# Two graph layers in one kernel: on VectorE, a step's one-hot places and masked rows are written ahead of the next block's compare

## The chip, the cores and the metric

The kernel runs on one core of one Trainium2 chip. The metric is the device time of one execution in microseconds; lower is better. Engine names are those of the profile: PE is TensorE (PEld its weight loads), DVE is VectorE, ACT is ScalarE, POOL is GpSimd, SP is the engine that issues most transfers.

## The reference, cut to what matters

Two message-passing layers run one after the other over 12,500 nodes with 16 features and 400,000 edges sorted by target, each followed by an added input and a layer norm. The change touches the first layer only:

```python
A = edge_emb[edge_type].reshape(-1, 16, 16)        # one of 8 matrices per edge
msg = jnp.einsum('emh,eh->em', A, features[edge_src])
m = jax.ops.segment_sum(msg, edge_dst, num_segments=n_nodes)
...                                                # a GRU cell with m and features
x = layernorm(x + h_new)
x = layernorm(x + sheaf_layer(x))                  # the second layer
```

## The kernel before

A first stage sorts the edges: each of the 128 partitions holds a list of 3,125 edges, which is cut into 25 tiles of 128 slots. A list reaches only 128 target nodes, so a target is a place within the list's window. Source nodes are cut into 98 blocks of 128.

The first layer (functions `window_pool`, `window_sync`, `window_act`, `window_pe`, `window_dve`) does two things at once, in 100 steps `it = 4*t + q` (t a tile, q one of four groups of 32 lists):

- **Expanding source blocks.** For block n, SP writes a table of which slot of each list wants which row (`write_places`, L824 and L825), then broadcasts it to all partitions as `A_RB` (L834, 2 MB) with the block's rows `A_XB` (L835). DVE compares `A_RB` with the lane number and so makes one-hot matrices in place (`transposed`, L1007). PE multiplies them with the rows (`source_rows`, L921), ACT copies the results to `A_ZS` (L876), POOL scatters them to the DRAM tensor `zx` (L802). ACT also sums the one-hots for the node degrees in four pieces (`degrees`, L882). `A_RB` has two buffers: the broadcast of block n waits on SP for `degrees` of block n-2.
- **Summing messages.** For step it, DVE writes one-hot target places `A_W` (`places`, L1013), the type masks `A_MK` (L1020) and the rows masked by type `A_XM` (`by_type`, three operations of L1026) from the tile `A_X` that SP loaded from `zx` (L841). PE multiplies `A_W` with `A_XM`: 96 matmuls into two banks in turn, 12 to a bank (`type_sums`, L943). ACT copies each bank to `A_GS` (L896, eight copies a step). PE counts edges per place (L951) and, one step later, multiplies `A_GS` by the edge matrices (`messages`, L959). DVE adds these sums up (`add_sums`, L1033 and L1035).

LEAD is 10: step it works on the messages of step it, the `source_rows` and `degrees` of block it+10, the compare of block it+11 and the broadcast of block it+12. The blocks below 11 are handled in a preamble. Each engine has its own program with its own order; they meet at semaphores. In the steps with expansion (it below 88) the orders are:

- PE: `source_rows(it+10)`, a transpose of block it+12's places (L929), `messages(it-1)`, `type_sums(it)`, `place_counts(it)`.
- ACT: the eight copies of `source_rows(it+10)`, a copy of the places (L868), `degrees(it+10)`, the eight copies of `type_sums(it)`.
- SP: the write and broadcast of block it+12, then the tile of step it+2.

The steps with expansion are 21 turns of a loop of four steps (L770) and four steps written out; 12 steps without expansion follow. `hold` (L245) waits on a semaphore and counts once on another one. `add_sums(it-1)` waits for `messages(it-1)`; `place_counts(it)` waits for `add_sums(it-1)`; `places(it)` waits for `place_counts(it-2)`.

Of the kernel before, what the change touches and what calls it, by code (L numbers as in the profile page):

```python
# [92 lines left out]
def edge_network(nc, x, src, dst, etype, edge_emb, w_ih, w_hh, b_ih, b_hh, W1, b1, W2, b2, out):  # L93
# [28 lines left out]
    with ctx:  # L122
# [120 lines left out]
        def hold(eng, semaphore, value):  # L243

            eng.wait_ge(semaphore, value)  # L245
            eng.sem_inc(gate, 1)
# [313 lines left out]
        with ExitStack() as ph:  # L560
# [48 lines left out]
            with nc.Block() as block:  # L609
# [171 lines left out]
                def known(t, k):  # L781

                    return not isinstance(t, int) or QUADS * t + k < BUCKETS
# [210 lines left out]
                def window_dve(dve):  # L994
                    def run_places(t, k):

                        u = k % 2
                        dve.wait_ge(f[f"sr{u}"], 16 * (2 * t + k // 2 + 1))
                        hold(dve, f[f"relw{u}"], 32 * (2 * t + k // 2 + 1))
                        if not isinstance(t, int) or QUADS * t + k > 1:  # L1000
                            hold(dve, f["r_ps"], QUADS * t + k - 1)
                        nc.vector.tensor_scalar(arelE[:, u, :], aSR[:, u, :], boff[:, bass.ds(QUADS * t + k, 1)], None, ALU.subtract).then_inc(f["rel"], 1)

                    def transposed(n, u, rb):

                        dve.wait_ge(f[f"rb{u}"], 16 * rb)
                        nc.vector.tensor_scalar(aRB[:, u, :], aRB[:, u, :], lane[:, 0:1], None, ALU.is_equal).then_inc(f["oht"], 1)  # L1007

                    def places(it, y):

                        rel = arelL[:, bass.ds(it, 1), :].rearrange("p o (j i) -> p (o j) i", i=2)
                        hold(dve, f["d_ps"], it + 1)
                        nc.vector.tensor_tensor(aW[:, y, :, :, :], iota2[:, :, :].unsqueeze(1).to_broadcast([P, KT // 2, P, 2]), rel.unsqueeze(2).to_broadcast([P, KT // 2, P, 2]), ALU.is_equal)  # L1013
                        dve.drain().then_inc(f["w"], 1)

                    def by_type(it, t, q):

                        y = q % 2
                        typ = atypL[:, bass.ds(it, 1), :].rearrange("p o k -> p (o k)")
                        nc.vector.tensor_tensor(aMK[:, :, :, :], iota2[:, 0:TYPES, :].unsqueeze(1).to_broadcast([P, KT, TYPES, 2]), typ.unsqueeze(2).unsqueeze(3).to_broadcast([P, KT, TYPES, 2]), ALU.is_equal)  # L1020
                        dve.drain()
                        dve.wait_ge(f[f"tile{y}"], 16 * (2 * t + q // 2 + 1))
                        for i in range(3):
                            part = aX[:, y, :, D * i:D * (i + 1)].rearrange("p k (h i) -> p k h i", i=2).unsqueeze(2).to_broadcast([P, KT, TYPES, D // 2, 2])
                            mask = aMK[:, :, :, :].unsqueeze(3).to_broadcast([P, KT, TYPES, D // 2, 2])
                            nc.vector.tensor_tensor(aXM[:, y, i, :, :, :].rearrange("p k t (h i) -> p k t h i", i=2), part, mask, ALU.mult)  # L1026
                        dve.drain().then_inc(f["xm"], 1)  # L1027

                    def add_sums(it, q):

                        hold(dve, f["d_ps"], it + 3)
                        hold(dve, f["y_ps"], it + 3)
                        nc.vector.tensor_tensor(aCnt[:, KT * q:KT * (q + 1)], banks[5][:, 0:KT], aCnt[:, KT * q:KT * (q + 1)], ALU.add)  # L1033
                        for h in range(2):
                            nc.vector.tensor_tensor(aWT[:, q, h, :], banks[4 + 2 * h][:, :], aWT[:, q, h, :], ALU.add)  # L1035
                        dve.drain().then_inc(f["added"], 1)

                    def step(it, t, q, expand):
                        if expand:
                            if known(t, q + LEAD + 1):  # L1040
                                transposed(it + LEAD + 1, (q + 1) % 2, 2 * t + (q + LEAD + 1) // 2 + 1)
                            if known(t, q + LEAD + 3):
                                run_places(t, q + LEAD + 3)
                        places(it, q % 2)
                        by_type(it, t, q)
                        add_sums(it - 1, (q - 1) % QUADS)

                    dve.sem_inc(f["rel"], 2)
# [26 lines left out]
                    for n in range(LEAD + 1):  # L1075
                        transposed(n, n % 2, n // 2 + 1)
                        run_places(0, n + 2)
                    steps(dve, step)
                    add_sums(ITERS - 1, QUADS - 1)
                    nc.vector.tensor_reduce(deg[:, :], adeg[:, :, :].rearrange("p h n -> p n h"), AX.X, ALU.add)  # L1080
# [991 lines left out]
```

## Time and profile before

| | us |
|---|---|
| median of 3 runs (lowest, highest) | 6642.59 (6635.51, 6645.47) |
| the profiled execution | 6634.63 |
| its span in the trace | 6632.8 |
| DVE busy | 4596.7 |
| PE busy (matmul) | 3721.3 |
| ACT busy | 3375.2 |

The profiled execution is 8 us below the median of the runs and 1.8 us longer than its span. Busy times are sums over very different stages: the sorting stage ahead keeps DVE at 90% and more, the second layer behind does so again; the stage of the change takes the stretch from about 700 to 2950 us.

Three words are used for the rows below. The copy stretch of a step runs from the end of its degree sums on ACT to the end of its eighth copy of `type_sums`. A step is called late when its masked rows (the third operation of L1026) are ready less than 1.6 us before the degree sums end, or after that; early when they are ready 3.5 us or more before; middle between. Rows 5 to 8 take in steps 1 to 86: the 20 steps with q=0 up to step 80, all early, stand apart; step 84 is among the late ones.

### The profile page before, as it was taken

To read this page: it belongs to the slowest core of one execution; us is meant where nothing else is said; L and a number is where in the kernel's file an instruction comes from. 1 tells how busy PE (TensorE), PEld (TensorE's weight loads), DVE (VectorE), ACT (ScalarE), POOL (GpSimd) and SP (SyncE) were. 2 spreads that over 40 slices of the span, in tenths; PEclk is the share of its full clock that TensorE was granted. 3 is DMA by queue.
4 is the path that set the end of the run, shared out by engine and by line. 5 is a ranking of instruction groups with operands and counts; after the bars stand their busy time and mean duration, and the time that the engine had idled before them with its cause. 6 is when DMAs were issued, how large, how long until landed. Compare 5 with 4: busy or idle time off the path is not lost. (4 is left out here: it accounts for less than half of the span.)

```text
span 6632.8 us, 181001 instructions
## 1 busy us (share of the span) xinstructions
PE 3721.3 (56%) x70387; PEld 2795.2 (42%) x70387; DVE 4596.7 (69%) x4704; ACT 3375.2 (51%) x5288; POOL 768.7 (12%) x794
## 2 busy tenths in 40 slices
PE   0002566666666666764367667666666666666620
PEld 0001454544544544543245455454545554544420
DVE  8902555555555555662268899999999999999951
ACT  5996666666666666621144444444444444444400
POOL 0001211111111111100000011111111111110010
PEclk9996677777677777785577778788887887886755
DMA  9304544444444544410577767777777777775422
GB/s 240 156 22 157 159 141 143 143 143 143 143 140 138 149 133 140 116 24 19 206 204 191 196 184 194 198 201 203 196 203 184 211 196 200 196 197 106 87 72 52
DMA packets 1517614, 1016.12 MB, mean 153 GB/s; under 512 B 1408792, under 2 KB 1409018, under 8 KB 1453031
## 3 DMA queue, kind: packets, MB, share of 16 engines
q1 hardware_dynamic: 1435320, 719.18, 43.4%
q0 software_dynamic: 45472, 260.14, 10.7%
q10 hardware_dynamic: 36102, 25.57, 1.5%
q8 instruction: 652, 10.68, 0.7%
q14 instruction: 68, 0.56, 0.0%
HBM read 715.71 MB, written 288.97 MB: 151 GB/s over the span
## 5 line engine op out<-in xcount | busy, mean ns | idle before, releaser
L943 PE MATMUL bank<-A_W,A_XM 128*128 128x128 bf16 x9600 | 791.1, 254 | 418.9 <-DVEq L1027 238.3
L943 PEld LDWEIGHTS bank<-A_W,A_XM 128*128 128x128 bf16 x9600 | 739.3, 115 | 593.1 <-issue 588.9
L1007 DVE TENSOR_SCALAR A_RB<-A_RB,lane 128x8192 bf16<-128x8192 bf16 x98 | 230.6, 2353 | 846.0 <-DMA A_RB<-relt 846.0
L882 ACT ACTIVATE A_junk<-A_RB 128x2048 bf16<-128x2048 bf16 x392 | 748.6, 1910 | 41.2 <-issue 4.8
L1026 DVE TENSOR_TENSOR A_XM<-A_X,A_MK 128x4096 bf16<-128x4096 bf16 x300 | 669.8, 2288 | 12.1 <-issue 7.7
L896 ACT COPY A_GS<-bank 128x512 f32<-128x512 f32 x800 | 463.9, 587 | 373.2 <-PE bank L943 335.5
L1689 ACT ACTIVATE B_H<-bank,b1c 128x512 f32<-128x512 f32 x800 | 484.7, 689 | 264.4 <-PE bank L1786 264.4
L1756 PE MATMUL bank<-B_XB,B_RB 128*128 128x32 bf16 x18816 | 514.4, 179 | 118.6 <-ACT B_ZS L1661 55.1
L1694 ACT ACTIVATE B_V<-bank,b2c 128x512 f32<-128x512 f32 x200 | 137.6, 688 | 834.5 <-PE bank L1795 834.5
L1756 PEld LDWEIGHTS bank<-B_XB,B_RB 128*128 128x128 bf16 x18816 | 497.2, 97 | 135.9 <-issue 129.0
L1733 PE MATMUL bank<-B_Zp,B_W 128*128 128x16 bf16 x9696 | 275.0, 173 | 486.7 <-DVE B_WinB L1851 473.9
L921 PE MATMUL bank<-A_XB,A_RB 128*128 128x48 bf16 x6272 | 311.4, 201 | 417.6 <-issue 205.7
L876 ACT CAST A_ZS<-bank 128x384 bf16<-128x384 f32 x784 | 341.6, 480 | 368.0 <-PE bank L921 365.2
L1733 PEld LDWEIGHTS bank<-B_Zp,B_W 128*128 128x128 bf16 x9696 | 266.2, 103 | 580.5 <-issue 580.2
L1931 DVE TENSOR_TENSOR B_OH<-iota,B_relT 128x4096 bf16<-128x4096 bf16 x196 | 448.7, 2289 | 49.2 <-issue 28.4
L921 PEld LDWEIGHTS bank<-A_XB,A_RB 128*128 128x128 bf16 x6272 | 261.1, 107 | 462.3 <-issue 449.8
L1661 ACT COPY B_ZS<-bank 128x512 f32<-128x512 f32 x392 | 228.8, 587 | 366.7 <-PE bank L1756 263.8
L1795 PE MATMUL bank<-B_H,W2bd 128*32 128x512 f32 x1600 | 307.2, 846 | 151.7 <-ACT B_S L1654 101.1
L802 POOL DMA_INDIRECT zx<-A_ZS,A_ixc x98 | 179.4, 1831 | 1539.9 <-ACT A_ZS L876 909.7
L1767 PE MATMUL bank<-B_XPD,B_WT 128*128 128x32 bf16 x9600 | 269.8, 181 | 117.6 <-issue 103.8
L1907 DVE TENSOR_SCALAR B_RB<-B_RB,lane 128x4096 bf16<-128x4096 bf16 x196 | 243.7, 1281 | 129.2 <-DMA B_RB<-relt 128.9
L959 PE MATMUL bank<-A_GS,embC 128*32 128x512 f32 x1616 | 322.1, 936 | 18.5 <-issue 13.3
(247 smaller groups left out, 6792.9 us busy)
## 6 DMA issues: line engine op xcount, KB each, us to landing
A_RB<-relt SPq DMA_DIRECT2D x98, 2048.0 KB, 7.4
B_RB<-relt SPq DMA_DIRECT2D x174, 1024.0 KB
B_WT<-reld SPq DMA_DIRECT2D x100, 1024.0 KB, 10.1
B_GB<-zs SPq DMA_DIRECT2D x100, 512.0 KB, 12.9
zd<-zeros SPq DMA_DIRECT2D x100, 384.0 KB
A_X<-zx SPq DMA_DIRECT2D x100, 384.0 KB, 9.2
zd<-B_Zp SPq DMA_DIRECT2D x100, 384.0 KB, 8.8
B_RB<-relt ACTq DMA_DIRECT2D x22, 1024.0 KB
```

The costliest lines, as they stand in the source:

```text
L876: nc.scalar.copy(aZS[:, ES * 3 * D * e:ES * 3 * D * (e + 1)], banks[e % 2][:, 0:ES * 3 * D]).then_inc(f["e_sb"], 1)
L882: last = nc.scalar.activation(ajunk[:, :], aRB[:, u, HC * LISTS // 2 * h:HC * LISTS // 2 * (h + 1)], ACT.Identity, accum_out=adeg[:, h, ba ...
L896: nc.scalar.copy(aGS[:, y, 512 * c:512 * (c + 1)], banks[2 + c % 2][:, :]).then_inc(f["g_sb"], 1)
L921: last = nc.tensor.matmul(banks[e % 2][:, 3 * D * j:3 * D * (j + 1)], aRB[:, u, P * (ES * e + j):P * (ES * e + j + 1)], aXB[:, u, :], star ...
L943: last = nc.tensor.matmul(banks[2 + c % 2][:, P * j:P * (j + 1)], aXM[:, y, i, k, :, :].rearrange("p t h -> p (t h)"), place_of(y, k), sta ...
L959: last = nc.tensor.matmul(banks[4 + c // 4 * 2][2 * D * (c % 4):2 * D * (c % 4 + 1), :], embC[:, :], aGS[:, y, 512 * c:512 * (c + 1)], sta ...
L1026: nc.vector.tensor_tensor(aXM[:, y, i, :, :, :].rearrange("p k t (h i) -> p k t h i", i=2), part, mask, ALU.mult)
L1689: last = nc.scalar.activation(wHs[:, c, :], banks[c][:, :], ACT.Relu, bias=b1c[:, :])
L1733: last = nc.tensor.matmul(banks[7][:, D * k:D * (k + 1)], wW[:, y, k // 2, :, k % 2], wZp[:, y, 1, k, i, :], start=(i == 0), stop=(i == 2))
L1756: last = nc.tensor.matmul(banks[e % 2][:, 2 * D * j:2 * D * (j + 1)], wRB[:, e // 2, P * (CAP // QUADS * (e % 2) + j):P * (CAP // QUADS * ...
L1795: last = nc.tensor.matmul(banks[4][2 * D * c:2 * D * (c + 1), :], W2bd[:, :], wHs[:, c, :], start=True, stop=True)
L1931: nc.vector.tensor_tensor(wOH[:, v, :, :, :], iota2[:, :, :].unsqueeze(1).to_broadcast([P, CAP // 4, P, 2]), wrelT[:, u, CAP // 2 * v:CAP ...
```

## The change

In `step` of `window_dve` two calls move ahead of two others. Nothing else differs; the waits inside each function are the same, and the programs of PE, ACT, POOL and SP are the same row for row.

```diff
                     def step(it, t, q, expand):
+                        places(it, q % 2)
+                        by_type(it, t, q)
                         if expand:
                             if known(t, q + LEAD + 1):
                                 transposed(it + LEAD + 1, (q + 1) % 2, 2 * t + (q + LEAD + 1) // 2 + 1)
                             if known(t, q + LEAD + 3):
                                 run_places(t, q + LEAD + 3)
-                        places(it, q % 2)
-                        by_type(it, t, q)
                         add_sums(it - 1, (q - 1) % QUADS)
```

Where the preamble passes into the loop, on DVE, before (L1007 is the compare of a block, L1002 the places of a later block; ISA and REGISTER_ALU rows are waits and counts):

```order
L1002 TENSOR_SCALAR A_relE<-A_SR,boff 128x64
L770 UNCONDITIONAL_BRANCH
L770 ISA
L1007 TENSOR_SCALAR A_RB<-A_RB,lane 128x8192
L998 ISA
L245 REGISTER_ALU
L245 ISA
L1002 ISA
L1002 TENSOR_SCALAR A_relE<-A_SR,boff 128x64
L245 REGISTER_ALU
L1013 ISA
L1013 TENSOR_TENSOR A_W<-iota,A_relL 128x4096
```

The same place on DVE in the changed program:

```order
L1002 TENSOR_SCALAR A_relE<-A_SR,boff 128x64
L770 UNCONDITIONAL_BRANCH
L770 ISA
L1013 ISA
L1013 TENSOR_TENSOR A_W<-iota,A_relL 128x4096
L1020 REGISTER_ALU
L1020 TENSOR_TENSOR A_MK<-iota,A_typL 128x512
L1022 ISA
L1026 TENSOR_TENSOR A_XM<-A_X,A_MK 128x4096 x3
```

The first thing in a step is now the places, the masks and the masked rows of this step; the compare of the next block stands behind them.

From one step's masked rows to the next step's places inside the loop, on DVE, before:

```order
L1026 TENSOR_TENSOR A_XM<-A_X,A_MK 128x4096 x3
L245 REGISTER_ALU
L1033 TENSOR_TENSOR A_cnt<-bank,A_cnt 128x32
L1035 TENSOR_TENSOR A_WT<-bank,A_WT 128x512 x2
L1007 TENSOR_SCALAR A_RB<-A_RB,lane 128x8192
L998 ISA
L245 REGISTER_ALU
L1002 ISA
L1002 TENSOR_SCALAR A_relE<-A_SR,boff 128x64
L1013 ISA
L1013 TENSOR_TENSOR A_W<-iota,A_relL 128x4096
```

And in the changed program:

```order
L1026 TENSOR_TENSOR A_XM<-A_X,A_MK 128x4096 x3
L1006 ISA
L1007 TENSOR_SCALAR A_RB<-A_RB,lane 128x8192
L998 ISA
L245 REGISTER_ALU x2
L1002 ISA
L1002 TENSOR_SCALAR A_relE<-A_SR,boff 128x64
L245 REGISTER_ALU
L1033 TENSOR_TENSOR A_cnt<-bank,A_cnt 128x32
L1035 TENSOR_TENSOR A_WT<-bank,A_WT 128x512 x2
L1013 ISA
L1013 TENSOR_TENSOR A_W<-iota,A_relL 128x4096
```

The places now follow directly on the sums of the step before, and the sums have the compare and its wait ahead of them.

## Rows read from the trace of the kernel before

**Rows 1.** The page's costliest groups: the degree sums on ACT.

```profile
L882 ACT ACTIVATE A_junk<-A_RB 128x2048 bf16<-128x2048 bf16 x392 | 748.6, 1910 | 41.2 <-issue 4.8
```

**Rows 2.** Who waited for whom, 711 to 2787 us (total, times, longest).

```profile
DVE A_RB L1007 <- DMA A_RB<-relt: 774.8, 86, 12.3
ACT A_GS L896 <- PE bank L943: 249.4, 436, 8.6
```

**Rows 3.** Timeline of step 29 (start, length, instruction, idle before and its releaser).

```profile
1398.69 6.70 DVE L1026 TENSOR_TENSOR A_XM<-A_X,A_MK 128x4096 bf16<-128x4096 bf16 x3
1405.81 8.06 PE L943 MATMUL bank<-A_W,A_XM 128*128 128x128 bf16 x96 [5.38 <-DVEq L1027]
1407.28 0.59 ACT L896 COPY A_GS<-bank 128x512 f32<-128x512 f32 x1 [1.29 <-PE bank L943]
1413.59 2.35 DVE L1007 TENSOR_SCALAR A_RB<-A_RB,lane 128x8192 bf16<-128x8192 bf16 x1 [6.40 <-DMA A_RB<-relt]
```

**Rows 4.** Timeline of step 32, the first of a turn of the loop.

```profile
1466.82 6.70 DVE L1026 TENSOR_TENSOR A_XM<-A_X,A_MK 128x4096 bf16<-128x4096 bf16 x3 [0.17 <-issue]
1468.09 0.80 PE L921 MATMUL bank<-A_XB,A_RB 128*128 128x48 bf16 x16 [6.77 <-issue]
1473.12 3.64 PE L959 MATMUL bank<-A_GS,embC 128*32 128x512 f32 x16 [0.29 <-issue]
1476.69 2.24 PE L943 MATMUL bank<-A_W,A_XM 128*128 128x128 bf16 x24
1482.75 6.91 PE L943 MATMUL bank<-A_W,A_XM 128*128 128x128 bf16 x72 [3.82 <-ACT A_GS L896]
```

**Rows 5.** Windows over the copy stretch, 20 steps with q=0 (length first, PEclk third from last).

```profile
1385.02:1392.79 7.77, 6.65 (x104) 6.53 (x104) 0.00 (x0) 4.59 (x9) 0.65 (x2) 0.78 0.85 284
...
1481.71:1490.29 8.58, 7.54 (x104) 7.57 (x104) 0.91 (x1) 4.59 (x8) 0.00 (x0) 0.61 0.92 284
...
sum 160.98, PE 139.03 PEld 136.77 DVE 10.46 ACT 91.87 POOL 1.84; mean PE 6.95 PEld 6.84 DVE 0.52 ACT 4.59 POOL 0.09
```

**Rows 6.** The same windows over the 19 late steps.

```profile
1405.99:1414.49 8.50, 8.50 (x128) 8.09 (x126) 2.10 (x4) 4.70 (x9) 0.46 (x2) 0.77 0.97 286
...
sum 157.43, PE 153.45 PEld 147.21 DVE 27.16 ACT 89.14 POOL 5.32; mean PE 8.08 PEld 7.75 DVE 1.43 ACT 4.69 POOL 0.28
```

**Rows 7.** The same windows over the 25 middle steps.

```profile
1263.52:1269.98 6.46, 5.27 (x104) 5.00 (x104) 0.00 (x0) 4.59 (x9) 0.24 (x2) 1.00 0.88 320
...
sum 180.60, PE 167.26 PEld 158.00 DVE 4.71 ACT 116.22 POOL 1.09; mean PE 6.69 PEld 6.32 DVE 0.19 ACT 4.65 POOL 0.04
```

**Rows 8.** The same windows over the 22 early steps with q=1, 2 or 3.

```profile
738.10:746.68 8.58, 7.46 (x104) 7.35 (x104) 1.12 (x1) 4.59 (x8) 0.38 (x2) 0.64 0.98 288
...
1912.37:1920.92 8.55, 7.44 (x104) 7.32 (x104) 0.86 (x1) 4.59 (x8) 0.14 (x1) 0.64 0.96 284
...
sum 171.21, PE 146.88 PEld 144.10 DVE 17.27 ACT 101.05 POOL 0.52; mean PE 6.68 PEld 6.55 DVE 0.78 ACT 4.59 POOL 0.02
```

**Rows 9.** Windows, 7 steps with q=3: whole steps, then their copy stretches.

```profile
sum 191.22, PE 102.19 PEld 75.55 DVE 94.84 ACT 113.65 POOL 16.98; mean PE 14.60 PEld 10.79 DVE 13.55 ACT 16.24 POOL 2.43
...
sum 46.35, PE 41.42 PEld 38.51 DVE 0.39 ACT 32.46 POOL 0.41; mean PE 5.92 PEld 5.50 DVE 0.06 ACT 4.64 POOL 0.06
```

**Rows 10.** Windows, the other 13 steps with q=3: whole steps, then their copy stretches.

```profile
sum 366.21, PE 206.47 PEld 158.22 DVE 175.40 ACT 210.70 POOL 31.69; mean PE 15.88 PEld 12.17 DVE 13.49 ACT 16.21 POOL 2.44
...
sum 102.42, PE 90.46 PEld 87.75 DVE 4.99 ACT 59.91 POOL 0.69; mean PE 6.96 PEld 6.75 DVE 0.38 ACT 4.61 POOL 0.05
```

**Rows 11.** Timeline of step 0.

```profile
696.21 7.91 SPq L841 DMA_DIRECT2D A_X<-zx  x2
702.99 2.35 DVE L1007 TENSOR_SCALAR A_RB<-A_RB,lane 128x8192 bf16<-128x8192 bf16 x1 [5.19 <-DMA A_RB<-relt]
708.75 6.70 DVE L1026 TENSOR_TENSOR A_XM<-A_X,A_MK 128x4096 bf16<-128x4096 bf16 x3 [0.16 <-issue]
715.87 8.27 PE L943 MATMUL bank<-A_W,A_XM 128*128 128x128 bf16 x96 [12.41 <-DVEq L1027]
```

**Rows 12.** By tile: time from issue to landing, of A_X, then of A_RB.

```profile
DMA to landing us min/median/max: 4.5/9.2/11.8
...
DMA to landing us min/median/max: 6.8/7.4/9.0
```

## The prediction

> **What bounds the kernel now.** I began with the waits of the stage that the change touches [rows 2]. DVE waits 774.8 us in 86 steps for the broadcast of `A_RB`, 9.0 us a step. That is time in which it could make masked rows, and it looks like the prize. But idle time counts only on the engine that sets the end, so the next view is the timeline of single steps.
>
> In step 29 [rows 3] the masked rows are ready at 1405.4 (1398.69 + 6.70). PE starts `type_sums` at 1405.81. ACT has ended its degree sums at 1405.99, where the copy stretch begins [rows 6], and gets its first copy after 1.29 us of idle time at 1407.28. The reader is to see that DVE is last here, and by how little. In step 32 [rows 4] the masked rows are ready at 1473.5. PE is still at `messages` until 1476.7, goes straight on to 24 matmuls (the two banks that it may fill), and then waits 3.82 us, because ACT is still at the degree sums of the same step. Its four pieces of 1.91 us are nearly nine tenths of the 8.5 us that this takes [rows 1]. So DVE isn't what is waited for; ACT is.
>
> The chain that sets the length of a step is therefore: the degree sums end on ACT; eight copies, in turn with the last 72 matmuls on PE; the place counts; `source_rows` in turn with its copies; the next degree sums. The masked rows come into it only where they are ready later than some 2.5 us before the degree sums end: 24 matmuls at 2.24 us [rows 4] must be through by then. The compare isn't on the chain at all: the one that starts at 1413.59 [rows 3] is step 30's, of block 41, and PE comes to that block's `source_rows` in its step 31, a whole step later.
>
> ACT's wait for `type_sums` is 249.4 us in all [rows 2], but 436 times, so most of it is the turn-taking inside the eight copies. What rules that is the copy stretch. With the eight copies alone it would be 4.59 us of ACT [rows 5]; it lasts 6.46 us where the granted clock is 1.00 [rows 7], 7.77 us at 0.78 and 8.58 us at 0.61 [rows 5].
>
> **The change part by part.** No instruction is added or removed; PE, ACT, POOL and SP keep their order. Four costs follow.
>
> *The masked rows come early in every step.* DVE goes from `add_sums` of the step before straight to the places. In step 32 PE ends `messages` at 1476.7, and `add_sums` follows it by about 2 us. Places, masks and masked rows take some 10 us, of which 6.7 are the masked rows. A step is 24.1 us long in the mean (2787 less 711, over 86 [rows 2]). So the masked rows of step 33 would end at 1476.7 + 2 + 10 = 1489, about 7 us into the copy stretch of step 32 that begins at 1481.7 [rows 5], and 14 us before the middle steps would need them. Every step with q = 1, 2, 3 then looks like a step with q=0 does now: PE does `messages`, 24 matmuls at once, and waits for ACT.
>
> What is that worth? The 20 steps with q=0 have it already, and their copy stretch is 160.98 / 20 = 8.05 us [rows 5]. The 66 others now: 19 late ones 157.43 / 19 = 8.29, 25 middle ones 180.60 / 25 = 7.22, 22 early ones 171.21 / 22 = 7.78 [rows 6 to 8], together 509.2 us. At 8.05 each they take 531.3 us. The late ones gain 0.24 us each and the others lose more: **22 us longer**, not shorter. The reason stands in the clock column. In a late step the matmuls run without a gap and the clock is up for most of them (0.77 in step 29). In a middle step the 24 matmuls end just as ACT comes free, and the 72 run at up to 1.00. In a q=0 step PE has stood idle for about 4 us, and the 72 begin at 1.2 GHz or fall to it: 0.61 to 0.78. Two steps with q=1 and 2 whose masked rows happened to be over 5 us early show that it isn't q that does it: 8.58 and 8.55 us at 0.64 [rows 8].
>
> *How much of that reaches the end.* Behind the copy stretch PE often waits for something that no engine releases (6.77 us in step 32 [rows 4]), and a later start eats a part of that wait. Measured on the steps with q=3: 7 with a mean stretch of 46.35 / 7 = 6.62 us take 191.22 / 7 = 27.32 us in all [rows 9]; 13 with 102.42 / 13 = 7.88 take 366.21 / 13 = 28.17 [rows 10]. So 0.85 of 1.26 us comes through, 0.68. The bounds are 0 and 1. I take 0.68: 22.1 x 0.68 = **+15.0 us**.
>
> *The first step.* In step 0 the masked rows wait behind the compare of block 11, which starts at 702.99 after 5.19 us of idle time; PE starts at 715.87 [rows 11]. Moved ahead, DVE is free at 697.8 and has places and masks done by about 701. Then it waits for the first tile: issued at 696.21, and landing after 9.2 us in the middle case [rows 11, 12], at 705.4. The masked rows end 6.7 us later, at 712.1, and PE starts 0.4 us behind, at 712.5: **-3.4 us**. With a landing after 4.5 us it would be -8 (bound), after 11.8 us -0.8.
>
> *What is queued behind the compare now.* `add_sums` stands behind a wait for the broadcast; PE's `place_counts` waits for `add_sums`, and the next step's places stand behind it on DVE. The broadcast is issued at the end of the degree sums and lands 7.4 us later, 9.0 at most [rows 12]; the compare takes 2.35 us, so it is done 9.8 to 11.4 us behind the degree sums. It starts no later than now, since the masked rows are out of its way by then. `add_sums` needs `messages` too, and these end 5 us before the next degree sums do (1476.7 against 1481.7), 19 us behind the last ones in a mean step. The new wait is over 8 us before that, and `place_counts` comes another 12 us on, behind the copies. I price it at nothing; it would cost from a landing on that is some 8 us late. The places of a later block follow the same broadcast as before, but for step 0, where they come 5 us later and aren't needed for a step. The tile's transfer on SP waits for earlier masked rows, which now come sooner: nothing.
>
> *The sum.* -3.4 + 15.0 = +11.6 us on the profiled execution's 6634.63: 6646. Its time lies 8 us below the median of the runs, so beside that median the forecast is 6642.6 + 11.6 = 6654 us, a change of +0.17%. A measurement of this kernel can tell about 0.2%, 13 us, from no change, so this is called no change, on the slow side.
>
> **A rule against it.** The Trainium skill ("TensorE: Matmul & The Clock Gate", under "What's actually happening") says of the climb from the lower to the higher clock that it costs under 1% of a typical kernel span and should not be fitted. By that rule the term of 15.0 us falls away and the late steps' wait comes back in full: the first rival below. The rows speak against leaving it out here: the same 72 matmuls take stretches of 6.46 and 8.58 us.
>
> **The rivals.**
>
> *Faster: the waits come back.* If the clock went by something other than the gap that the early matmuls leave, each late step would become a middle one: 19 x (8.29 - 7.22) = 20.3 us, of which 0.68 is 13.8, and with the first step -17.2 us: 6625 beside the median, -0.26%. For it: ACT does wait for PE in the late steps. Against it: the 20 steps with q=0 have the masked rows in time and are not as short as a middle step; they come in two kinds, like 7.77 and 8.58 [rows 5].
>
> *Slower: the clock's loss comes through whole.* With the pass-through at 1, +22.1 - 3.4 = +18.7: 6661, +0.28%. For it: in the late and early steps with q=1 and 2 the wait behind the copies is shorter than with q=3, so there is less to eat. Against it: the q=3 rows, where the most is lost, give 0.68. It decides above a pass-through of 0.76.
>
> *Slower: the broadcast is slowed.* DVE would now run its masked rows while `A_RB` is being written, and before it was idle then [rows 2, 3]. No row shows both at once for long. If each landing took 0.3 us longer, and three steps of four wait on PE behind that traffic, 66 x 0.3 = 20 us come on top: 6674, +0.47%. The bounds are 0 and the 1.6 us between middle and longest landing [rows 12].
>
> **How the numbers follow.** Forecast, within 0.2%: 0.45. Waits come back, faster: 0.18. Loss comes through whole: 0.29. Broadcast slowed: 0.08. So faster 0.18, same 0.45, slower 0.37. The time is that of the likeliest, 6654. The range runs from the first rival's 6625 to the last one's 6674; what lies beyond, the far half of each of these two, is under 2 in 10. Since both signs hold much of the chance: the forecast's own range, with the first step between -8 and -0.8 and the pass-through between 0.4 and 0.76, is 6643 to 6656.
>
> **What would show it.** Right: DVE's masked rows end before the degree sums of their step begin; ACT has no first copy later than 0.3 us behind its degree sums but in step 0; copy stretches of 7.6 to 8.7 us with no 6.5 among them, at a granted clock of 0.6 to 0.8; the compare begins about as long behind the issue of its broadcast as now; the last step with expansion ends 0 to 20 us later than now. Wrong: copy stretches with a mean under 7.7 us, which would show that the early matmuls don't cost the clock; landings of `A_RB` with a middle value above 7.7 us; `place_counts` waiting for DVE; or `type_sums` still waiting for masked rows in the loop, which would show a wait that I have not seen.

## The result, and the profile after

The changed kernel takes 6556.07 us (median of 4 runs, 6552.23 to 6561.9) against 6644.03 us (4 runs, 6635.51 to 6647.26) of the kernel before on the same chip: ratio 0.9868, 95% interval 0.9856 to 0.988. It is 88 us faster. The forecast was 6654 us, no change; the range ended at 6625. Its profiled span is 6552.9 us, 79.9 less than before, and the stage of the change gives more than that: the degree sums of step 87 end 1989.75 us behind those of step 0 (710.96 to 2700.71), and 2077.95 before (708.72 to 2786.67), 88.2 us more; the rest of the program is 8 us longer.

The same view as in [rows 2], who waited for whom in that stretch of the changed kernel (total, times, longest):

```profile
DVE A_cnt L1033 <- PE bank L959: 627.1, 87, 13.3
PE bank L943 <- ACT A_GS L896: 407.2, 86, 5.4
ACT A_GS L896 <- PE bank L943: 262.9, 436, 6.7
PE bank L921 <- issue: 123.5, 33, 6.8
DVE A_RB L1007 <- DMA A_RB<-relt: 104.2, 85, 3.1
PE bank L943 <- DVEq L1027: 11.2, 1, 11.2
```

DVE's wait for the broadcast is gone (774.8 in [rows 2]) and stands at L1033 now, where DVE waits for `messages`: an engine ahead of its work, which costs nothing. `type_sums` waits for ACT in every step and for masked rows once, in step 0. That the masked rows no longer hold `type_sums` was forecast. What was not is the fourth row. Two rows of the kernel before that the prediction had not picked out, from the answer that [rows 2] come from:

```profile
PE bank L943 <- DVEq L1027: 216.2, 65, 12.4
PE bank L921 <- issue: 202.3, 55, 7.6
```

PE's wait at the start of `source_rows` for something "that no engine releases" is 78.8 us shorter. On ACT, which carries the chain, the wait for `source_rows` falls by 99.8 us; its row before, then after:

```profile
ACT A_ZS L876 <- PE bank L921: 340.0, 370, 8.4
```

```profile
ACT A_ZS L876 <- PE bank L921: 240.2, 357, 7.7
```

The copy stretches, to set beside [rows 5 to 8]: windows of the changed kernel over the 66 steps that are not the q=0 ones (length first, PEclk third from last).

```profile
738.63:747.21 8.58, 7.52 (x104) 7.48 (x104) 7.79 (x5) 4.58 (x8) 0.24 (x2) 0.62 0.97 285
760.57:768.37 7.80, 6.67 (x104) 6.55 (x104) 6.78 (x4) 4.59 (x8) 0.21 (x2) 0.78 0.91 294
...
sum 524.53, PE 452.80 PEld 443.83 DVE 454.80 ACT 302.76 POOL 19.91; mean PE 6.86 PEld 6.72 DVE 6.89 ACT 4.59 POOL 0.30
```

They are 524.53 / 66 = 7.95 us in the mean, none under 7.62: 15 us longer than the 509.2 before. So the copies got slower, as forecast, and the kernel got faster all the same: over all 87 steps the copy stretches took 12.6 us more (686.3 to 698.9) and the rest of the steps 100.8 us less (1391.7 to 1290.9). Whole steps show where, from one end of the degree sums to the next; first before, steps 1 to 82 with q = 1, 2, 3 (21, 21 and 20 steps):

```profile
sum 497.08, PE 353.35 PEld 268.80 DVE 290.43 ACT 342.93 POOL 107.23; mean PE 16.83 PEld 12.80 DVE 13.83 ACT 16.33 POOL 5.11
...
sum 481.23, PE 331.44 PEld 252.51 DVE 286.83 ACT 341.17 POOL 94.61; mean PE 15.78 PEld 12.02 DVE 13.66 ACT 16.25 POOL 4.51
...
sum 557.43, PE 308.65 PEld 233.78 DVE 270.23 ACT 324.35 POOL 48.68; mean PE 15.43 PEld 11.69 DVE 13.51 ACT 16.22 POOL 2.43
```

and after:

```profile
sum 448.25, PE 314.36 PEld 240.78 DVE 289.80 ACT 340.41 POOL 89.86; mean PE 14.97 PEld 11.47 DVE 13.80 ACT 16.21 POOL 4.28
...
sum 462.85, PE 316.99 PEld 240.01 DVE 274.34 ACT 339.86 POOL 79.18; mean PE 15.09 PEld 11.43 DVE 13.06 ACT 16.18 POOL 3.77
...
sum 541.55, PE 314.25 PEld 241.70 DVE 280.45 ACT 323.82 POOL 59.34; mean PE 15.71 PEld 12.08 DVE 14.02 ACT 16.19 POOL 2.97
```

The steps with q=1 give 48.8 us of the 88 (23.67 to 21.35 us each), q=2 gives 18.4, q=3 15.9; those with q=0 take 21.25 and 21.24.

What PE waits for shows in step 29, on PE alone, before:

```profile
1413.70 0.94 PE L951 MATMUL bank<-onesB,A_W 128*128 128x1 bf16 x32
1414.68 0.21 PE L921 MATMUL bank<-A_XB,A_RB 128*128 128x48 bf16 x2
1416.79 0.72 PE L921 MATMUL bank<-A_XB,A_RB 128*128 128x48 bf16 x14 [1.90 <-issue]
```

and after:

```profile
1394.82 0.94 PE L951 MATMUL bank<-onesB,A_W 128*128 128x1 bf16 x32
1395.80 0.60 PE L921 MATMUL bank<-A_XB,A_RB 128*128 128x48 bf16 x16
```

Before, PE breaks off after two matmuls of `source_rows`, and the profile shows nothing that it waits for. The transfers in the microsecond in which it breaks off, before, 1414 to 1415 us (GB/s in 40 slices; packets, MB and share by queue):

```profile
GB/s 184 184 184 184 832 173 180 173 173 173 184 173 173 173 188 173 173 173 184 169 173 165 165 165 157 154 146 150 142 134 154 146 138 123 134 154 108 131 146 131
...
q8 instruction: 1, 0.02, 8.2%
```

and after, 1380 to 1381 us:

```profile
GB/s 11 0 0 0 0 0 0 0 0 0 0 0 0 0 0 0 0 0 0 0 0 0 41 717 72 123 103 93 52 41 21 10 0 0 0 0 0 0 0 0
...
q8 instruction: 1, 0.02, 7.3%
```

The spike is one 16 KB packet of queue 8, "instruction"; such a packet is called a fetch below. Before, it begins at 1414.1, 8.1 us behind the degree sums (1405.99) and amid SP's transfers; it lasts 1.3 us (8.2% of a microsecond on 16 engines), and PE goes on 1.4 us behind its end. After, it begins at 1380.58, 6.5 us ahead of the degree sums (1387.04), and PE never runs dry.

No view says whose program a packet holds. That these are TensorE's shows in where PE stops, before, for more than 1 us: in 17 of the 21 steps with q=1, always ahead of the third matmul of `source_rows`, and in 20 of the 21 with q=2, always ahead of the 25th. Each time it goes on 1.25 to 1.79 us behind the end of such a packet. After, no step with q=1 has the gap, and 9 with q=2 do, at the same place (16.7 us in all, 35.8 before).

The page counts 652 such packets with 10.68 MB, before and after; nine fall into each turn of the loop of L770. The Trainium skill ("Trainium Architecture — The Big Picture", "The software stack") has the runtime move the instruction streams into the engines' memories when the program is loaded; in this trace they go on coming while the loop runs, and PE waits for them.

### The profile page after: what moved, and what is told of

Its sections match the earlier page's. It is cut to its first block and busy times, and to the rows that moved or that the text cites. A ratio compares the mean times of both kernels' runs of the same rounds, so it can differ in the third digit from the quotient of the medians.

```text
span 6552.9 us, 181001 instructions
## 1 busy us (share of the span) xinstructions
PE 3710.1 (57%) x70387; PEld 2788.4 (43%) x70387; DVE 4609.1 (70%) x4704; ACT 3370.0 (51%) x5288; POOL 717.1 (11%) x794
## 3 DMA queue, kind: packets, MB, share of 16 engines
q8 instruction: 652, 10.68, 0.7%
## 5 line engine op out<-in xcount | busy, mean ns | idle before, releaser
L921 PE MATMUL bank<-A_XB,A_RB 128*128 128x48 bf16 x6272 | 297.3, 196 | 335.5 <-ACT A_ZS L876 136.3
L1033 DVE TENSOR_TENSOR A_cnt<-bank,A_cnt 128x32 f32<-128x32 f32 x101 | 19.4, 192 | 643.3 <-PE bank L959 639.0
L921 PEld LDWEIGHTS bank<-A_XB,A_RB 128*128 128x128 bf16 x6272 | 246.4, 104 | 381.5 <-issue 361.9
L1007 DVE TENSOR_SCALAR A_RB<-A_RB,lane 128x8192 bf16<-128x8192 bf16 x98 | 230.6, 2353 | 170.5 <-DMA A_RB<-relt 170.2
L1786 PE MATMUL bank<-B_xxT,M1r 32*128 32x512 f32 x1600 | 281.8, 778 | 105.6 <-ACT B_xxT L1684 105.6
```

Source lines behind the costliest of these rows:

```text
L921: last = nc.tensor.matmul(banks[e % 2][:, 3 * D * j:3 * D * (j + 1)], aRB[:, u, P * (ES * e + j):P * (ES * e + j + 1)], aXB[:, u, :], star ...
L1786: last = nc.tensor.matmul(banks[c][:, :], M1r[2 * D * c:2 * D * (c + 1), :], wxxT[2 * D * c:2 * D * (c + 1), h, :], start=True, stop=True)
```

## The experiments

**Theory 1:** PE asks for the next piece of its program when it passes a certain place in it. With late masked rows it stands at `type_sums` of q=1 until about the end of the degree sums, asks only then, and the piece comes behind SP's broadcast; the change lets PE pass early. **Rival 2:** VectorE's new order itself frees PE. **Rival 3:** the lateness of the masked rows was the cost. **Rival 4:** PE just asks late, whatever else is moved.

Steps are timed as above (mean us by q, steps 1 to 82), in the one profiled execution of each kernel; the fetch is the first packet of queue 8 that begins less than 9 us ahead of the end of the degree sums or behind it, start less that end, mean over the 19 steps with q=1 from 5 to 77. Ratios are against the kernel before on the same chip.

| kernel | median us | ratio (95%) | q=0 | q=1 | q=2 | q=3 | fetch, q=1 |
|---|---|---|---|---|---|---|---|
| before | 6644.03 | | 21.25 | 23.67 | 22.92 | 27.87 | +7.1 (one at -0.1) |
| after | 6556.07 | 0.9868 (0.9856-0.988) | 21.24 | 21.35 | 22.04 | 27.08 | -6.6 |
| 1 after, PE gated | 6714.38 | 1.0114 (1.0094-1.0134) | 22.93 | 23.68 | 23.92 | 28.51 | +7.6 in 14, +4.9 in 5 |
| 2 before, 64 counts | 6705.84 | 1.01 (1.0077-1.0123) | 25.54 | 21.23 | 24.27 | 27.35 | -3.5 |
| 3 after, 64 counts | 6633.53 | 0.9987 (0.9977-0.9998) | 25.36 | 21.39 | 21.32 | 27.06 | -6.8 |
| 4 before, loop turned | 6517.51 | 0.9814 (0.9795-0.9834) | 20.77 | 24.51 | 22.58 | 21.72 | +8.4 |
| 5 before, spare matmuls | 6582.48 | 0.992 (0.9904-0.9937) | 21.13 | 22.06 | 22.65 | 27.39 | +4.8 |
| 6 after, spare matmuls | 6530.28 | 0.984 (0.9824-0.9856) | 21.05 | 21.39 | 21.19 | 27.08 | -6.4 |
| 7 gated, half broadcast | 6665.38 | 1.0045 (1.0029-1.0061) | 22.99 | 23.31 | 23.18 | 28.05 | +6.7 in 14, +4.6 in 5 |
| 8 after, loop turned | 6445.63 | 0.9709 (0.9693-0.9725) | 20.68 | 21.61 | 22.76 | 21.97 | -6.5 |
| 9 gated, late broadcast | 6755.96 | 1.0174 (1.0157-1.0191) | 23.02 | 23.78 | 23.75 | 30.97 | +7.8 |
| 10 turned, spare | 6465.82 | 0.974 (0.9724-0.9756) | 22.06 | 21.48 | 21.07 | 21.80 | -6.6 |
| 11 after, late rows in q=1 | 6606.52 | 0.9949 (0.993-0.9969) | 21.47 | 22.92 | 22.64 | 27.30 | 0.0 to 0.7 in 6, later in 13 |
| 12 the same, late broadcast | 6587.66 | 0.9919 (0.9901-0.9936) | 21.30 | 21.95 | 22.85 | 27.13 | 0.1 to 6.9 |

**1. PE held at `type_sums` until the degree sums end,** in the changed kernel:

```diff
+                        if expand:
+                            hold(pe, f["degc"], it + LEAD + 2)
                         type_sums(it, y)
```

> The changed order on VectorE, but TensorE waits in every step with expansion for the degree sums of that step before it starts the 96 matmuls, so that its first 24 run after that point and not 5 us before it. Theory 1 (the gain comes from TensorE's own program being brought in: passing the first 24 matmuls before the 2 MB broadcast starts lets the next piece of the program be fetched ahead of it): the waits of TensorE at the start of source_rows that nothing releases come back, some 2 to 3 us in the second step of a turn and about 2 us in the third, and with about 1.3 us of later copies a step the time is at or above the kernel before, 6640 to 6720. Rival 2 (VectorE's new order itself frees TensorE, for instance because the compare no longer runs beside source_rows): those waits stay as short as in the changed kernel, and the time is the changed kernel's plus 88 x 0.6 to 1.3 us, 6605 to 6670. The waits decide, not the total.

The fetch is back behind the degree sums, but the waits that were to decide did not come back:

```profile
PE bank L921 <- issue: 112.2, 45, 5.5
```

That is less than the 123.5 us of the changed kernel. The gate lengthens every copy stretch (9.9 us in q=1), so PE comes to `source_rows` only when the late fetch is through, and the longer stretches alone (157 us in 87 steps) are the whole loss of 158 us. By its own sign the run missed theory 1: it shows that holding PE at `type_sums` brings the fetch late, not what a late fetch costs, and it doesn't part theory 1 from rival 4.

**2 and 3. 64 empty counts among `type_sums` of q=0,** which move all later places of PE's program by 64 instructions and leave DVE's order alone; in the kernel before (2) and after (3):

```diff
+                            if c == 2:
+                                for _ in range(pad):
+                                    pe.sem_inc(gate, 1)
                             hold(pe, f["g_sb"], EG * it + c + 1)
```

> The order of before, with 64 empty counts on TensorE in the first step of each turn, where it waits for ScalarE anyway. Everything behind them in the loop stands 64 instructions further on in TensorE's program. Theory 1: the point from which the next piece is asked for moves out of the matmuls that wait for the masked rows into the messages ahead of them, so the wait in the second step goes (2.1 us x 21) and perhaps that in the third (1.9 us x 21): 6560 to 6605. Rival 2 (VectorE's order matters) and rival 3 (the masked rows' own lateness was the cost): no change, 6636 to 6652.

> The changed order with the same 64 empty counts. Theory 1: the rest of the wait in the third step of a turn (source_rows and its copies take 5.0 us there against 4.0 in the first two) goes too, 21 us: 6530 to 6545; or, if the shift puts another point into the time of the broadcast, a wait appears in another step and the time is up to 30 us above the changed kernel. Rivals 2 and 3: no change, 6548 to 6564.

Both missed their times, because the counts themselves cost 4.1 to 4.3 us in each step with q=0. The steps show the rest: without any change on DVE, q=1 falls from 23.67 to 21.23 us, and the wait turns up in q=2 (24.27); in the changed kernel q=2 falls from 22.04 to 21.32. In run 2 the masked rows of q=1 came earlier too, so rival 3 was not out.

**4. PE's loop turned:** the order of PE's work is the same, but the jump back stands ahead of `messages` and no longer ahead of `source_rows`. In the kernel before; 8 is the same edit in the changed kernel.

```diff
-                        if expand:
-                            source_rows(n, y, 2 * t + (q + LEAD) // 2 + 1)
...
                         messages(it - 1, 1 - y)
                         type_sums(it, y)
                         place_counts(it, y)
+                        if expand and not (isinstance(it, int) and it == QUADS * LAST - 1):
+                            source_rows(n, 1 - y, 2 * t + (q + 1 + LEAD) // 2 + 1)
...
+                    source_rows(LEAD, 0, LEAD // 2 + 1)
+                    slot_places(LEAD + 2, 0)
                     steps(pe, step)
```

> The order of before on VectorE; TensorE does the same work in the same order, but its loop is turned, so that the jump back stands behind source_rows and ahead of the messages, where TensorE has some 3 us to spare, and not ahead of source_rows. Theory 1: the 7.2 us that TensorE waits at the start of each turn move to a place where most of them are hidden; up to 21 x 6 = 126 us less, but all points at which the program is fetched move too, so between 6520 and 6640. Rival 2 and 3: no change, 6636 to 6652.

The time lies 2.5 us below the range of theory 1 and far below that of rivals 2 and 3. q=3 falls from 27.87 to 21.72 us with nothing changed but where the jump stands: PE waits for its program there too. q=1 is no better: `type_sums` starts there 0.2 us behind the end of the degree sums, and the fetch comes at +8.4 us.

**5 and 6. The 64 instructions as 32 spare one-column matmuls** ahead of `type_sums` of q=0, overwritten by it; before (5) and after (6):

```diff
+                            if c == 0:
+                                for _ in range(spare):
+                                    nc.tensor.matmul(banks[2][:, 0:1], place_of(y, 0), onesB[:, :], start=True, stop=True)
```

> The order of before, with 32 spare matmuls of one column (64 instructions of TensorE's program, about 1 us) ahead of the first step's type_sums in each turn, where TensorE waits for ScalarE afterwards. Unlike the 64 empty counts they shouldn't lengthen that step. Theory 1 (TensorE's program is fetched in pieces; a piece asked for once the broadcast runs comes behind it): the fetch that in the kernel before starts 7.5 us behind the degree sums of the second step of a turn comes ahead of them, the wait of the second step goes, about 2.4 x 21 = 50 us: 6580 to 6605; if another fetch falls into the broadcast instead, its wait shows in another step. Rival 2 (only VectorE's order counts): no wait changes, 6636 to 6655.

> The changed order with the same 32 spare matmuls. The 64 counts took the third step's wait away but cost 4.1 us in the first step of each turn; the spare matmuls should do the first without the second. Theory 1: the third step's fetch moves from 7.0 us behind the degree sums to ahead of them, source_rows takes 4.0 instead of 5.0 us there, 20 us less than the changed kernel: 6528 to 6545. Rival 2: 6550 to 6565.

Both times came in as theory 1 has it, and q=0 paid nothing. In run 6 the fetch of q=2 moved ahead of the degree sums as expected, to 6.5 us. In run 5 that of q=1 did not: it came at +4.8 us in the mean, 16 of 19 at 4.8 to 6.7, which is early enough that PE no longer breaks off in `source_rows`. Run 5 takes 0.8% off the old kernel with DVE's order and the late masked rows (1.45 us ahead of the degree sums in q=1, 1.48 before) untouched: rivals 2 and 3 give no reason for that.

**7. The gated kernel with half of each broadcast** from block 2 on; it leaves out half of the compared places.

```diff
+                        wide = LISTS * CAP if isinstance(n, int) and n < 2 else LISTS * HC
+                        sp.dma_start(aRB[:, u, 0:wide], relrow[bass.ds(n, 1), 0:wide].to_broadcast([P, wide])).then_inc(f[f"rb{u}"], 16)
```

> The gated kernel (TensorE's first matmuls behind the degree sums) with only half of each broadcast from block 2 on, so half of the compared places are left out of the computation. Theory 1: the fetch of the second step, which there starts 7.6 us behind the degree sums when the broadcast is through, starts some 3.5 us sooner, at 3.5 to 5. Rival 4 (the fetch is that late because TensorE only then comes to the place in its program that asks for it): it stays at 7 to 8 us.

Neither: the broadcast lands after 4.9 us instead of 7.4, and the fetch of q=1 comes 0.9 us sooner in most steps.

**8. The changed kernel with the loop turned.**

> The changed order on VectorE together with TensorE's turned loop. Theory 1: both gains stand side by side, the jump's wait hidden behind the degree sums (125 us in the kernel with the old order) and masked rows that no longer hold TensorE: steps of about 21.3 us, 6410 to 6460. If the turned loop's points of fetching lie badly, one step of four keeps a wait of 2 to 3 us: up to 6490. Rival 2 gives no reason for the turned loop's gain at all.

As expected, and the fastest kernel of the study: 0.9709 of before. At the jump into its step 32 PE goes from the counts into `source_rows` at once, and its wait stands ahead of `messages`:

```profile
1394.92 0.94 PE L951 MATMUL bank<-onesB,A_W 128*128 128x1 bf16 x32
1395.89 0.60 PE L921 MATMUL bank<-A_XB,A_RB 128*128 128x48 bf16 x16
...
1400.98 0.32 PE L929 MATMUL bank<-identB,A_relE 128*64 128x128 bf16 x1
1405.08 3.63 PE L959 MATMUL bank<-A_GS,embC 128*32 128x512 f32 x13 [3.79 <-issue]
```

It costs little there: the degree sums of that step run until 1410.20.

**9. The gated kernel with the broadcast behind the fifth copy,** which ends 7.35 us behind the degree sums.

```diff
+                        if it is not None:
+                            hold(sp, f["g_sb"], EG * it + 7)
                         sp.dma_start(aRB[:, u, :], relrow[bass.ds(n, 1)].to_broadcast([P, LISTS * CAP])).then_inc(f[f"rb{u}"], 16)
```

> The gated kernel (the changed kernel in which TensorE starts type_sums only when the degree sums of its step have ended), and SP now issues the 2 MB broadcast of A_RB only behind the fifth of the step's eight copies, about 7.4 us behind the degree sums instead of 0.4. Nothing is left out. It parts theory 1 (the fetch of TensorE's program is asked for when TensorE comes through the gate, and then stands behind the broadcast) from rival 4 (TensorE asks only that late). TensorE's own matmuls have the same places in both kernels. Theory 1: the first fetch behind the degree sums, which the gated kernel has at +5.4 us in q=0 and +4.9 or +7.6 in q=1, comes at +1.5 to +3.5 in both; in return the fetches at the loop's jump back, at +9.8 and +10.6 us in q=3, fall into the broadcast and come 2 to 5 us later, so the wait of TensorE there grows from 5.7 to 8 to 11 us, and the time is 6740 to 6850 us. Rival 4: the first fetches stay at +5.4 and +7.6, and the time is 6700 to 6735 us.

It splits the theory. The fetch of q=0 comes at +2.5 us instead of +5.4: it had stood behind the broadcast. Those at the jump come at 12.4 and 13.5 instead of 9.8 and 10.6, now while the broadcast runs. PE at the jump of step 31, first in run 1, then here (means of 20 jumps: 4.82 and 7.44 us):

```profile
1490.20 0.80 PE L921 MATMUL bank<-A_XB,A_RB 128*128 128x48 bf16 x16 [4.85 <-issue]
```

```profile
1510.52 0.80 PE L923 MATMUL bank<-A_XB,A_RB 128*128 128x48 bf16 x16 [7.72 <-issue]
```

But the fetch of q=1 stays at +7.8, and the first packet of the broadcast comes only at 8.3 us or later. In step 29 (degree sums until 1447.05), transfers from 1454.5 to 1455.5:

```profile
GB/s 0 0 0 0 0 0 0 0 0 0 0 0 0 0 0 0 655 0 0 0 0 0 0 0 0 0 0 0 0 0 0 0 0 0 0 0 0 0 0 0
...
q8 instruction: 1, 0.02, 8.4%
```

For that fetch, in the gated kernel, rival 4 holds: PE asks late.

**10. The turned loop of 8 with the spare matmuls of 6.**

> The changed kernel with the loop of TensorE turned (as in the run of 6445.6 us) and the 32 spare one-column matmuls in type_sums of q=0 as well. Nothing is left out. In the turned loop the source_rows of q=2 still take 5.7 us instead of 4.0, with a fetch at +8 us. Theory 1: 64 instructions more ahead of it let TensorE pass the place for that fetch among the first 24 matmuls, as in the loop that is not turned: source_rows of q=2 at 4.0 us, 21 x 1.6 = 34 us less, 6400 to 6425 us. Rival 2 and 3 (VectorE's order, the masked rows): nothing of that moves with TensorE's program, 6440 to 6460 us. If the places shift so that another step pays, it would show as a step longer by 1 to 2 us with q=0, 1 or 3, and 6430 to 6480 us.

The forecast of theory 1 missed; what came is its last alternative, another step that pays. q=2 falls from 22.76 to 21.07 us as expected (35 us), but q=0 rises from 20.68 to 22.06 (28 us): its first copy waits 2.3 us, with a fifth fetch in most of these steps. The wait was for the most part moved on, not removed. The steps are those of the fastest of the four executions, 6439.81 us; by the medians this kernel is 20 us slower than run 8, and where the slower executions lose it no trace shows.

**11. The masked rows late again in q=1,** with PE's program instruction for instruction that of before and after:

```diff
+                        if expand and q == 1:
+                            hold(dve, f["relr"], it + LEAD + 3)
                         for i in range(3):
```

> The changed kernel, and in the steps with q=1 alone VectorE's three operations for the masked rows wait until ScalarE has copied the places of a later block (8.7 us ahead of the end of the degree sums). Nothing is left out, and TensorE's program is the one of before and after, instruction for instruction. The masked rows of q=1 are ready some 1.5 us ahead of the end of the degree sums, as in the kernel before; those of q=0, 2 and 3 stay early. Theory 1: TensorE passes the place in the first matmuls of type_sums late again, the fetch of q=1 goes from -6.6 us back to +5 to +9, behind the broadcast, source_rows start 2 to 3 us later, and a step with q=1 takes 23.2 to 24 us instead of 21.35: 21 x 2.2 = 46 us, 6595 to 6615 us. Rival 2 (VectorE's order itself frees TensorE): the compare still stands behind the masked rows, so 6550 to 6570 us. Rival 3 (the lateness itself was the cost, through the copies): the copy stretch of q=1 grows and the first copy comes later than 0.5 us, with no gap ahead of source_rows.

50 us of the gain are gone, as theory 1 has it, 33 of them in q=1 and 13 in q=2. And the run parts rival 3 from the rest by itself: in all its steps with q=1 (but one by 0.1 us) PE starts `type_sums` 1.08 us ahead of the end of the degree sums, yet the fetch comes at 0.0 to 0.7 us in some and at 5.1 to 9.1 in others. Whole steps, the 6 with the early fetch:

```profile
930.19:951.65 21.46, 15.81 (x225) 12.52 (x222) 19.59 (x18) 16.28 (x26) 6.03 (x6) 0.81 0.55 158
1400.61:1421.03 20.42, 15.28 (x225) 11.32 (x222) 19.02 (x18) 16.31 (x26) 6.08 (x6) 0.83 0.58 166
...
sum 124.63, PE 92.86 PEld 69.83 DVE 115.24 ACT 97.80 POOL 36.37; mean PE 15.48 PEld 11.64 DVE 19.21 ACT 16.30 POOL 6.06
```

and the 11 from step 5 on with a fetch at 7.0 us or later:

```profile
1117.87:1142.71 24.84, 16.48 (x225) 13.13 (x222) 19.54 (x18) 16.31 (x25) 5.67 (x6) 0.77 0.47 136
...
sum 268.00, PE 187.43 PEld 143.35 DVE 210.09 ACT 179.41 POOL 67.06; mean PE 17.04 PEld 13.03 DVE 19.10 ACT 16.31 POOL 6.10
```

20.77 us against 24.36 in the same kernel with equally late masked rows. Late rows with an early fetch are even shorter than the steps of the changed kernel (21.35). So the lateness costs nothing by itself; the late fetch does. PE in the step that begins at 930.19, then in the one at 1117.87:

```profile
937.51 0.94 PE L951 MATMUL bank<-onesB,A_W 128*128 128x1 bf16 x32
938.48 0.60 PE L921 MATMUL bank<-A_XB,A_RB 128*128 128x48 bf16 x16
```

```profile
1126.19 0.21 PE L921 MATMUL bank<-A_XB,A_RB 128*128 128x48 bf16 x2
1129.19 0.70 PE L921 MATMUL bank<-A_XB,A_RB 128*128 128x48 bf16 x14 [2.79 <-issue]
```

and the fetch of each, from 930 to 931 and from 1126 to 1127 us:

```profile
GB/s 0 0 0 0 0 0 0 0 655 0 0 0 0 0 0 0 0 0 0 0 0 0 0 0 0 0 0 0 0 0 0 0 0 0 0 0 0 0 0 0
...
q8 instruction: 1, 0.02, 7.8%
...
GB/s 188 180 173 184 188 173 173 180 188 184 184 184 184 184 184 184 844 173 173 165 177 165 169 173 173 161 165 165 173 169 161 169 169 161 161 165 165 146 127 116
...
q8 instruction: 1, 0.02, 9.5%
```

**12. Run 11 with the broadcast of q=1 behind the fifth copy** (the edit of run 9, for that step alone).

> The kernel of the run before, and in the steps with q=1 alone SP issues the 2 MB broadcast of A_RB only behind the fifth of the eight copies (some 5.4 us behind the degree sums instead of 0.4). Nothing is left out, TensorE's program is unchanged. Theory 1 (the fetch is asked for as soon as the late masked rows let TensorE go on, and then stands behind the broadcast): the fetch of q=1 comes at -0.5 to +1.5 us, nothing is waited for ahead of source_rows, and a step with q=1 takes 21.3 to 21.8 us: 6550 to 6575 us. Rival 4 (with late masked rows TensorE asks only late, broadcast or not): the fetch stays at +5 or later, the wait ahead of source_rows too, 23.2 to 24 us a step, and 6595 to 6620 us.

Between the two: 21.95 us a step. Of 19 fetches 4 come at 0.1 to 0.6 us, 4 at 2.0 to 3.4, and 11 at 4.7 to 6.9, all of them no later than the first packet of the broadcast, and again with `type_sums` at -1.08 us in each. So part of the delay was the broadcast (22.92 to 21.95 us), and the rest comes without it, as rival 4 has it.

## Why the prediction was wrong

**The step that failed is "How much of that reaches the end".** It took PE's wait "for something that no engine releases" for a fixed thing that a later start can only eat into, and read its pass-through of 0.68 off steps with q=3, where the wait belongs to the jump back. The wait was for PE's program, and when that comes depends in part on when PE gets on into `type_sums` (run 11), which is what the change moves. In place of +15.0 us this part gave 15 us longer copy stretches and, against them, the 99.8 us that ACT no longer waits for `source_rows`, while PE's wait that no engine releases fell by 78.8 us. That wait stood in plain sight, 6.77 us in [rows 4]; I never asked what ends it.

- *What bounds the kernel.* Right that DVE's long wait is no prize and that ACT's degree sums and copies carry the chain. Incomplete: in three steps of four PE's wait for its program stood in the chain as well.
- *The masked rows come early.* Right: some 14 to 22 us ahead of the end of the degree sums in the loop, and copy stretches of 7.95 us where 8.05 were forecast, none of the 6.45 us kind. The price was 15 us, not 22.
- *The first step.* Right in kind, -1.9 us instead of -3.4: the first copy waits 6.75 us instead of 8.62, since the tile landed only at 709.1, 10.7 us after its issue. Step 0 of the changed kernel, for [rows 11]:

```profile
698.45 7.35 SPq L841 DMA_DIRECT2D A_X<-zx  x2
...
709.11 6.70 DVE L1026 TENSOR_TENSOR A_XM<-A_X,A_MK 128x4096 bf16<-128x4096 bf16 x3 [5.74 <-DMA A_X<-zx]
...
717.70 0.59 ACT L896 COPY A_GS<-bank 128x512 f32<-128x512 f32 x1 [6.75 <-PE bank L943]
```

- *What is queued behind the compare.* The price of nothing was right: `place_counts` never waits for DVE, and the broadcast still lands after 7.4 us [rows 12], so "the broadcast is slowed" didn't happen.
- *The rivals.* "The waits come back" had the sign, not the cause or the size: its 20 us were to come from shorter copy stretches, which got longer. No rival had PE's program.
- *The sums.* Two are off and decide nothing: a mean step is 23.9 us (2077.95 / 87), not 24.1, and with a first step of -0.8 and a pass-through of 0.76 the forecast's own range ends at 6659, not 6656.
- *A rule against it.* The rule of the Trainium skill ("TensorE: Matmul & The Clock Gate", "What's actually happening"), not to fit the climb of the clock, would have left out a term that proved real (15 us). That term is 0.2% of the time, within the under 1% that the page states; the error lay elsewhere.

Shown: the late fetch makes the long step (run 11, within one kernel, and PE going on just behind each packet), holding `type_sums` back makes late fetches likely (after against run 11), and SP's transfers delay a fetch that meets them (run 9, q=0 and the jump). For q=2 the gaps at the 25th matmul fell by 19.1 us, about the 18.4 gained; that this too came from earlier masked rows is only argued, as is q=3, since no run isolated them.

Open: what sets the time of a fetch. With `type_sums` at the same place it begins at 0.1 us in one turn and at 6.9 in another, both ahead of the broadcast (run 12). Step 1 of the kernel before had its masked rows 5.5 us early and its fetch at +7.7 all the same, and in the changed kernel the fetch of step 29 begins 1.4 us ahead of the first matmul of `type_sums` (1381.98). So the place in the program that theory 1 speaks of was not found.

## What to carry to other kernels

A wait that the profile gives to no engine need not be a constant: look in the transfers for the instruction queue just ahead of it, and ask when the engine could first have asked. In a loop whose program is fetched anew in every turn, letting TensorE run ahead into its next stretch before a big transfer starts was worth more here than the copy time it cost; and it pays to put the jump back where another engine is busy anyway (q=3: 27.1 to 22.0 us). Test a program's layout with spare work on the engine itself, not with counts, and expect a shift of places to move a wait as easily as to end it.

## What the runs showed of the hardware

- TensorE's program was moved in 16 KB pieces while the loop ran; nine packets of that queue fell into a turn of four steps. In the kernel before, PE stopped 37 times for more than 1 us in the middle of `source_rows` and went on 1.25 to 1.79 us behind the end of such a packet. A piece at 7 us or later instead of 0.7 or earlier made a step 3.6 us longer (run 11). At the jump back PE waited 4.82 us in the mean of run 1 and 7.44 us in run 9, where the broadcast ran at the time.
- 64 empty counts on TensorE cost 4.1 to 4.3 us, 64 to 67 ns each, while 32 spare one-column matmuls with their weight loads in the same step cost nothing that shows (21.13 against 21.25 us).
